# Attention on one core: the copy of the old pair's output moved from behind the fourth exponential to between the third and the fourth

**Profile.** The page is one execution under the profiler, slowest core; times in us unless marked ns, Lnnn a source line. Parts: engine busy times, 40 slices in busy tenths (PEclk is TensorE's granted clock), DMA queues, the critical chain, the costliest instruction groups (busy, mean ns, idle before and its releaser), DMA issues. The chain is left out here.

```text
span 1755.7 us, 25929 instructions
## 1 busy us (share of the span) xinstructions
PE 1352.0 (77%) x8410; PEld 658.6 (38%) x8411; DVE 1160.9 (66%) x2117; ACT 793.6 (45%) x1612; POOL 286.3 (16%) x478
## 2 busy tenths in 40 slices
PE   5889836799999999999999678989841667566456
PEld 5556623112221222121121265666631353435425
DVE  5534467899999999999998255434468455126763
ACT  2212225288888888888888422322220122111202
POOL 0514413121022003100000004204401300010030
PEclk9989969599999999999999868999955879566578
DMA  6101122011122111122110064001110000000001
GB/s 214 40 27 47 42 69 28 10 23 23 23 26 26 25 24 23 23 26 27 25 24 5 4 188 126 19 19 45 42 52 10 1 4 6 1 0 2 0 10 49
DMA packets 53981, 60.50 MB, mean 34 GB/s; under 512 B 14513, under 2 KB 42385, under 8 KB 52593
## 3 DMA queue, kind: packets, MB, share of 16 engines
q1 hardware_dynamic: 49520, 50.12, 13.8%
q0 software_dynamic: 4352, 8.99, 1.5%
HBM read 32.00 MB, written 16.40 MB: 28 GB/s over the span
## 5 line engine op out<-in xcount | busy, mean ns | idle before, releaser
L1294 DVE TENSOR_REDUCE at_negm<-at_ps_s 128x1 f32<-128x1024 f32 x512 | 605.7, 1220 | 44.5 <-PE at_ps_s L1338 37.3
L1323 ACT ACTIVATE at_pT<-at_ps_p 128x512 f32<-128x512 f32 x1024 | 536.0, 603 | 101.6 <-PE at_ps_p L1351 101.5
L1338 PE MATMUL at_ps_s<-a_KT,a_QT 48*128 48x512 bf16 x1024 | 344.7, 396 | 5.6 <-DVE at_negm L1294 3.0
L1351 PE MATMUL at_ps_p<-a_QT,a_KT 50*128 50x512 bf16 x1024 | 315.6, 385 | 35.3 <-ACT at_pT L1323 29.5
L1372 PE MATMUL at_ps_o<-at_pT,a_vx 128*9 128x512 f32 x2048 | 269.3, 598 | 21.0 <-ACT at_oT L1311 21.0
L1351 PEld LDWEIGHTS at_ps_p<-a_QT,a_KT 50*128 50x128 bf16 x1024 | 76.2, 94 | 360.0 <-ACT at_pT L1323 332.5
L1338 PEld LDWEIGHTS at_ps_s<-a_KT,a_QT 48*128 48x128 bf16 x1024 | 75.2, 94 | 92.1 <-DVE at_negm L1294 70.1
L1263 POOL TENSOR_TENSOR at_mp<-at_negm,g_zero 128x16 bf16<-128x16 f32 x32 | 6.9, 215 | 598.3 <-DVE at_negm L1294 443.3
L2236 DVE RECIPROCAL sc_sq<-sc_sq 128x128 f32<-128x128 f32 (+11 forms) x27 | 20.3, 751 | 74.5 <-ACT sc_sq L2206 74.5
L1372 PEld LDWEIGHTS at_ps_o<-at_pT,a_vx 128*9 128x9 f32 x2048 | 31.4, 88 | 81.9 <-issue 43.0
L841 DVE TENSOR_TENSOR fax_gu<-fax_ps_b,fax_sg 128x352 f32<-128x352 f32 x36 | 18.9, 524 | 60.6 <-ACT fax_sg L817 60.6
(11 more groups left out here) (467 smaller groups left out, 2315.2 us busy)
## 6 DMA issues: line engine op xcount, KB each, us to landing
g_xwgu<-xwgu SPq DMA_DIRECT2D x4, 1536.0 KB, 26.2
Hs<-fill SPq DMA_DIRECT2D x2, 2600.0 KB, 10.6
a_QT<-a_parts SPq DMA_DIRECT2D x64, 48.0 KB
a_KT<-a_parts SPq DMA_DIRECT2D x64, 48.0 KB
g_xwd<-xwd SPq DMA_DIRECT2D x4, 768.0 KB, 29.4
g_w<-w SPq DMA_DIRECT2D x2, 1232.0 KB, 15.0
fax_hs<-Hs SPq DMA_DIRECT2D x18, 130.0 KB
fbx_hs<-Hs SPq DMA_DIRECT2D x18, 130.0 KB, 2.2
```

The lines of the kernel that those rows point to most:

```text
L1294: nc.vector.tensor_reduce(out=negm[:, u, at:at + 1], in_=ps_s[:, h, :], axis=AX.X, op=ALU.max, negate=True).then_inc(s_mx, 1)
L1323: nc.scalar.activation(pT[:, (PT_ * i + s) % 3 * 4 + n, :], ps_p[:, k % SLOTS, :], ACT.Exp, scale=SCALE).then_inc(s_e, 1)
L1338: mm = nc.tensor.matmul(ps_s[:, h, half * CW:(half + 1) * CW], QT[r, i % RING, t * P:(t + 1) * P], KT[r, i % RING, half * CW:(half + 1) * ...
L1351: nc.tensor.matmul(ps_p[:, k % SLOTS, :], KT[r, i % RING, s * P:(s + 1) * P], QT[r, i % RING, half * CW:(half + 1) * CW], start=True, stop ...
```

**Starting point.**

| what | before |
|---|---|
| median of three runs | 1756.19 us (1753.65 to 1756.28) |
| the profiled execution's own time | 1757.46 us |
| span of its profile | 1755.7 us |
| mean granted TensorE clock | 0.871 of full speed |
| PE busy | 1352.0 us (77%) |
| DVE busy | 1160.9 us (66%) |
| ACT busy | 793.6 us (45%) |
| POOL busy | 286.3 us (16%) |

**Reference program.**

```python
q = rms_norm(proj(Wq), qn_w)          # (4, 16, 1024, 8)
k = rms_norm(proj(Wk), kn_w)
v = proj(Wv)
scores = einsum('bhnd,bhmd->bhnm', q, k) * 8 ** -0.5
attn = softmax(scores, axis=-1)
out = einsum('bhnm,bhmd->bhnd', attn, v)
return out.transpose(0, 2, 1, 3).reshape(B, N, D) @ Wo.T
```

**Patch.** In step 1 of every pair but the first, the copy of the old pair's output is issued inside the loop over the four exponentials, behind the third; the fourth follows the copy. Everything else is the same, TensorE's program too.

```diff
                         act.wait_ge(s_p, k + 1)
                         nc.scalar.activation(pT[:, (PT_ * i + s) % 3 * 4 + n, :], ps_p[:, k % SLOTS, :], ACT.Exp,
                                              scale=SCALE).then_inc(s_e, 1)
-                    if s == 1 and i:
-                        evac_out(i - 1)
+                        if s == 1 and n == 2 and i:
+                            evac_out(i - 1)
             evac_out(PAIRS - 1)
```

**Outcome.** Run time went down by 0.87%.

| what | before | after |
|---|---|---|
| median | 1755.58 us (1753.65 to 1756.28, 4 runs) | 1740.12 us (1738.75 to 1740.87, 4 runs) |
| the profiled execution's own time | 1757.46 us | 1740.87 us |
| span of its profile | 1755.7 us | 1739.1 us |
| mean granted TensorE clock | 0.871 | 0.870 |
| PE busy | 1352.0 us | 1353.6 us |

The ratio of after to before is 0.9913, with a 95% interval of 0.9896 to 0.993: about 15.5 us faster. The median of before has one more run in it than the one ahead of the prediction. Every engine does the same work, and their busy times differ by 1.6 us at most; what went is idle time.

What follows compares the result with a forecast made beforehand. The prediction took VectorE's row maxima to pace the attention stage, starved at each new pair by TensorE's wait for the copy. 31 pairs times 0.48 us, 14.9 us, off 1756.2 us gave 1741.3 us, between 1738.0 and 1746.0.

Steps and rivals of the forecast that it cites:

- VectorE's row maxima pace the stage: Attention stage: VectorE's row maxima set the pace, eight at a stretch without gap (9.48 to 9.69 us), idling twice a pair.
- the prediction's sum: Over the attention stage: 31 pairs times 0.48 us is 14.9 us, taken from 1756.2 us, giving 1741.3 us.
- The wait for the copy comes out as VectorE's longer gap: At a new pair, TensorE's 0.68 us wait delays score matmuls and starves VectorE; its gap should shrink from 0.77 to 0.29 us.
- the two gaps: VectorE's two idle times in a pair, 0.29 and 0.77 us, each ended by a score matmul; together 36.9 us.
- It is the product's start that counts, not ScalarE's order: A new pair's first value product, held by next to nothing but the copy, starts 0.48 us earlier as the copy does.
- The size: one start interval, 0.48 us: On ScalarE, swapping copy and fourth exponential starts the copy near 709.11, not 709.60: 0.48 us earlier in each pair.
- The late fourth exponential stays hidden: Fourth exponential moves to 709.60, done about 710.21; its key-side matmul stands behind the value product, ending near 710.9.
- The danger named: Late fourth exponential holds up key-side matmuls; the exponential, matmul and product loop takes 0.48 us a pair: 1771 us; slower 0.02.
- The copy's own condition is met: The old pair's last value product is done by the copy's earlier start; ScalarE idled before only one of 32 copies.

**Why the prediction was right.**

The main cause, as the runs show it: the first value product of each pair waits for ScalarE's copy of the tile it will overwrite, that copy now starts one ScalarE slot earlier, and the wait fell from 0.68 to 0.19 us, 31 times: 15.2 us of the 15.5 us between the medians. Predicted were 1741.3 us; measured were 1740.12.

One step missed, and the time came out right in spite of it: that VectorE's row maxima pace the stage, eight at a stretch with no gap. The timeline joins eight maxima into one row. Taken singly, in the kernel before (start us, us taken; idle before and its end), TensorE and ScalarE first, VectorE below:

```profile
703.69 0.38 PE L1338 MATMUL at_ps_s<-a_KT,a_QT 48*128 48x512 bf16 x1
...
703.89 2.06 ACT L1323 ACTIVATE at_pT<-at_ps_p 128x512 f32<-128x512 f32 x4 [0.31 <-PE at_ps_p L1351]
...
704.17 0.09 PEld L1338 LDWEIGHTS at_ps_s<-a_KT,a_QT 48*128 48x128 bf16 x1 [0.38 <-DVE at_negm L1294]
...
704.53 0.09 PEld L1351 LDWEIGHTS at_ps_p<-a_QT,a_KT 50*128 50x128 bf16 x1 [0.27 <-ACT at_pT L1323]
...
704.54 0.39 PE L1351 MATMUL at_ps_p<-a_QT,a_KT 50*128 50x512 bf16 x1
...
704.86 1.05 PE L1372 MATMUL at_ps_o<-at_pT,a_vx 128*9 128x512 f32 x8
...
705.84 0.39 PE L1351 MATMUL at_ps_p<-a_QT,a_KT 50*128 50x512 bf16 x1
...
706.26 2.06 ACT L1323 ACTIVATE at_pT<-at_ps_p 128x512 f32<-128x512 f32 x4 [0.31 <-PE at_ps_p L1351]
```

```profile
701.76 2.36 DVE L1294 TENSOR_REDUCE at_negm<-at_ps_s 128x1 f32<-128x1024 f32 x2 [0.29 <-PE at_ps_s L1338]
...
704.14 1.22 DVE L1294 TENSOR_REDUCE at_negm<-at_ps_s 128x1 f32<-128x1024 f32 x1
...
705.28 1.21 DVE L1294 TENSOR_REDUCE at_negm<-at_ps_s 128x1 f32<-128x1024 f32 x1
```

The maximum at 704.14 starts 0.07 us after the score matmul of 703.69 ends, and 1.23 us after the maximum ahead of it (702.90, the second in the first row); the next one follows after 1.14 us. So VectorE waits about 0.09 us for TensorE here, and so step after step: of the stage's 256 second maxima, 243 start 0.06 to 0.07 us after the end of their score matmul, all but the first 13.

What closes on itself is the loop of ScalarE and TensorE: from the third of a step's four exponentials (703.89) to the key-side matmul (scores by key, which the exponentials read) that needs its slot (704.54), the value product (704.86), the key-side matmul behind it (705.84) and the next third exponential (706.26), 2.37 us. TensorE waits for VectorE once in it (0.38 us, until 704.17), but behind that it waits another 0.27 us for the exponential. The product is a link of this loop, so its wait for the copy lengthens the pair directly. The score matmuls stand behind the product too, which makes VectorE late by as much, and so the prediction's sum is the same by either path. This is read from the trace; no run changes VectorE's speed.

The other steps:

- *The wait for the copy comes out as VectorE's longer gap.* Right. Where the product waited, the gap followed: 0.68 us of wait went with 0.77 us of gap (kernel before), 0.26 with 0.35 (old order, only 8 columns copied), 0.19 with 0.28 (changed kernel), and 1.17 with 1.26 (the copy one place later than in the kernel before). Each gap is 0.09 us above the wait, so none of it is absorbed. The 36.9 us that the prediction gives for the two gaps hold 5.2 us from the first steps of the stage as well; its sum does not use them.
- *It is the product's start that counts, not ScalarE's order.* The prediction's sum rests on this. With the new order kept but the product made to wait for the fourth exponential too, the kernel took 1755.92 us, as before the change. With the old order kept and the copy cut to 8 columns, the stretch from first to last copy still fell from 623.1 to 610.0 us; that kernel leaves most of the output out, so its whole time says nothing.
- *The size: one start interval, 0.48 us.* Right; the copy starts 0.49 us behind the third exponential. The intervals between starts count here, not the 0.6 us that a row shows, as ScalarE's neighbours overlap: the copy in the kernel before took 0.61 us, and the next exponential started 0.48 us behind it. The Trainium skill, "Perfetto Trace Analysis", section "Optimizing Scalar/DVE Operations", puts ScalarE's overhead per instruction on PSUM at about 51 ns of engine time, and about twice that in the profile, since the half for the write's acknowledgement overlaps with the next instruction. With that and the 0.833 ns an element of the Trainium skill's "ScalarE: Activation LUTs", section "Step-by-step: what each stage is for", an estimate for 512 elements is 0.478 us from start to start and 0.53 us for a row. The trace agrees on the first, 0.48 to 0.49 us for copy and exponential alike; its rows are longer, 0.59 to 0.62 us, and there the measurement decides.
- *The late fourth exponential stays hidden.* Right. The matmul that needs its slot stands behind the value product and started 0.98 us behind the product's start, before the change and after. The exponentials of the next step started 1.46 us behind the third one, before 1.45. The danger named, that the loop of exponential, matmul and product takes the delay over, did not come true at this place.
- *The copy's own condition is met.* Right: it starts 0.49 us behind the third exponential, at once when ScalarE is free, and idles before only the very last copy (1.2 us).

What the prediction left unsaid is how near the next limit is. With the copy one more place ahead, behind the second exponential, the kernel took 1738.73 us, not the 1734 that removing all the 0.19 us of wait would give. There the third exponential pays for what the copy wins: unlike the fourth, it is a link of the loop that leads to the product, and the key-side matmul right ahead of the product waited 0.17 us for it. How far a shorter loop would shorten the steps, with VectorE's 0.09 us a step as the slack that is left, no run here shows.

**What to carry to other kernels.**

When one in-order engine does both a copy that frees a shared PSUM tile and a row of work items, find for each which later instruction waits for it, and put first the one that is needed first; here the copy was needed at once and the fourth exponential only behind a 1.05 us product. The gain here was the number of seams, where a new pair begins, times the start interval of the instruction that was passed (31 times 0.49 us), since that instruction's own consumer had slack; one place further, the third exponential had none and nearly all gain stopped. And look at an engine's instructions singly before calling it the one that sets the pace: a row of eight hid a wait of 0.09 us a step. "Perfetto Trace Analysis" of the Trainium skill, section "Matmuls", advises rotating independent matmul groups through PSUM banks so that a copy overlaps the next group's matmuls. This kernel has one tile for its sums, and TensorE waited 0.68 us for it at each seam. No run here gives it a second tile.

**What the hardware showed that was not expected.**

The copy one place later cost more than its 15 us, since a wait of 1.17 us in the last pair, where TensorE has no query-side matmuls left to do, was followed by a fall of the granted clock to the lower of its two levels (1.2 GHz): 0.57 on average over the last 24 us of the stage, and steps of 3.66 us in place of 2.37. The value product right behind the wait took 1.34 us, not 1.05, and from 986 to 988 us the clock was 0.50. In the kernel before, with a wait of 0.68 us, the last 18 us of the stage ran at 1.00, and after the change the last 17 us too. That the longer wait caused the fall is not shown: it is one profile, and four of 13 runs of the kernel before, with its wait of 0.68 us, also took 8 us more than the median at a lower mean clock (1764.2 to 1764.9 us at 0.866 or 0.867); they have no profile.
